# Two attentions and two expert layers on one core: fp32 score tiles of 64 rows in the first attention, two halves of head groups in the second

**Trace summary.** The page is one execution under the profiler, slowest core; times in us unless marked ns, Lnnn a source line. Parts: engine busy times, 40 slices in busy tenths (PEclk is TensorE's granted clock), DMA queues, the critical chain, the costliest instruction groups (busy, mean ns, idle before and its releaser), DMA issues.

```text
span 253.4 us, 4641 instructions
## 1 busy us (share of the span) xinstructions
PE 234.3 (92%) x1380; PEld 180.3 (71%) x1380; DVE 179.5 (71%) x488; ACT 165.8 (65%) x395; POOL 121.5 (48%) x111
## 2 busy tenths in 40 slices
PE   0889999989999999999598999899999999999993
PEld 0568994955878897889375546468878878888872
DVE  5689993597576855699869864567776874756693
ACT  2799999663489677640338489875586576565550
POOL 4703776484047564979300002700797430974540
PEclk9999999999999999999959999999999999999998
DMA  7940000000039908500500000003600005400002
GB/s 212 309 155 1 4 0 3 1 0 3 0 98 287 324 13 215 116 3 1 186 6 3 0 5 3 0 4 84 250 4 0 0 3 173 162 0 0 3 0 83
DMA packets 7060, 17.18 MB, mean 68 GB/s; under 512 B 1483, under 2 KB 2092, under 8 KB 6654
## 3 DMA queue, kind: packets, MB, share of 16 engines
q1 hardware_dynamic: 6814, 16.58, 21.4%
q10 hardware_dynamic: 224, 0.32, 0.4%
HBM read 16.21 MB, written 0.62 MB: 66 GB/s over the span
## 4 chain that ended last, share of the span: by engine, by line
PE 76%; DVE 10%; ACT 7%; issue 3%; POOL 1%; DMA 1%; ACTq 0%; POOLq 0%; DVEq 0%
PE psum L1068 12%; PE psum L1070 11%; PE psum L1069 11%; PE psum L1210 6%; ACT xn L662 4%; DVE neg_max L1037 4%; PE psum L1217 3%; PE psum L1219 3%; PE psum L1218 3%; PE psum L1169 3%; PE psum L1160 3%; PE psum L1290 3%; PE psum L1261 2%; PE psum L1114 2%; PE psum L1138 2%
## 5 line engine op out<-in xcount | busy, mean ns | idle before, releaser
L639 POOL TENSOR_TENSOR act_s<-act_s,spread 128x512 f32<-128x512 f32 x48 | 60.8, 1290 | 45.1 <-DMA spread<-cw 27.0
L1068 PE MATMUL psum<-xT_hi,w_hi 128*128 128x512 f32 x108 | 44.8, 415 | 0.0
L1070 PE MATMUL psum<-xT_hi,w_lo 128*128 128x512 f32 x108 | 42.2, 391 | 0.0
L1069 PE MATMUL psum<-xT_lo,w_hi 128*128 128x512 f32 x108 | 42.2, 390 | 0.0
L732 ACT ACTIVATE act_s<-psum 128x512 f32<-128x512 f32 x54 | 31.2, 597 | 9.9 <-PE psum L1070 6.1
L914 DVE TENSOR_TENSOR q<-psum,q 128x512 fp32r<-128x512 f32 x36 | 24.5, 687 | 12.7 <-ACT q L742 12.4
L742 ACT CAST q<-psum 128x512 fp32r<-128x512 f32 x36 | 21.1, 585 | 18.0 <-PE psum L1219 9.1
L1016 DVE TENSOR_TENSOR psum<-psum,act_s 128x512 f32<-128x512 f32 x36 | 24.3, 693 | 8.3 <-PE psum L1070 4.8
L1037 DVE TENSOR_REDUCE neg_max<-psum 128x2 f32<-128x308 f32 x64 | 26.2, 469 | 3.4 <-PE psum L1245 3.1
L692 ACT ACTIVATE prob<-psum,neg_max 128x154 f32<-128x154 f32 x64 | 24.4, 448 | 4.1 <-DVE neg_max L883 4.0
L1068 PEld LDWEIGHTS psum<-xT_hi,w_hi 128*128 128x128 f32 x108 | 20.3, 188 | 5.8 <-issue 0.8
(11 more groups left out here) (154 smaller groups left out, 522.9 us busy)
## 6 DMA issues: line engine op xcount, KB each, us to landing
spread<-cw SPq DMA_DIRECT2D x16, 256.0 KB, 5.2
spread<-cw SPq DMA_DIRECT2D x8, 512.0 KB, 5.4
w_src<-in_w SPq DMA_DIRECT2D x2, 1152.0 KB, 5.4
w_src<-in_w SPq DMA_DIRECT2D x1, 2304.0 KB, 11.7
w<-in_w SPq DMA_DIRECT2D x1, 576.0 KB, 7.2
X<-in_x SPq DMA_DIRECT2D x2, 256.0 KB, 4.3
wq_src<-in_wq SPq DMA_DIRECT2D x2, 256.0 KB, 4.5
out<-X SPq DMA_DIRECT2D x2, 256.0 KB, 2.0
```

The source lines that it names most:

```text
L639: pool.tensor_tensor(g, g, spread[:, slot, :], ALU.mult).then_inc(weighed, 1)
L1068: pe.matmul(dst, w_hi, m_hi, start=True, stop=False)
L1069: pe.matmul(dst, w_hi, m_lo, start=False, stop=False)
L1070: return pe.matmul(dst, w_lo, m_hi, start=False, stop=True)
```

**Timings so far.**

| | before |
|---|---|
| median of 3 runs | 255.75 us (255.57 to 255.96) |
| the profiled execution's own time | 255.82 us |
| its span in the profile | 253.4 us |
| mean granted clock of TensorE | 0.984 |
| busy: TensorE, its weight loads | 234.3 us, 180.3 us |
| busy: VectorE, ScalarE, GpSimd | 179.5 us, 165.8 us, 121.5 us |

**Task.**

```python
x = x + xattn0(layernorm(x), ctx)   # 8 heads of 64, context of 154 rows of 96 features
x = x + ffn0(layernorm(x))          # 16 experts of 64 (4 of 2 groups chosen), 1 shared of 128
x = x + xattn1(layernorm(x), ctx)   # 16 heads of 8
x = x + ffn1(layernorm(x))          # 8 experts of 256 (2 chosen), 1 shared

# each attention
attn = softmax(einsum('bhsd,bhld->bhsl', q, k) * scale)
out = einsum('bhsl,bhld->bhsd', attn, v) @ Wo
```

**Modification.**

- The scores of the first attention are fp32 products of 64 rows (one head), one head in rows 0 to 63 and the next in rows 64 to 127 by `tile_position`, each into a bank of its own. A `scores` step covers two pairs of heads. Queries and keys are kept as one fp32 copy instead of a high and a low part; ScalarE copies the keys and two of the eight query tiles, VectorE the other six.
- The second attention's maxima, their transposes, their DMA and the exponentials are split into groups 0, 1 and groups 2, 3 of the heads.
- Its keys' and values' weights are loaded ahead of the constants, and its key and value buffers no longer lie where the first attention's are, so they wait for nothing of it.
- TensorE runs three fp32 products of zeros before its first step.
- `product3` uses the high half of the activations in its first two products and waits for the low half before the third. The transposes (`xT`) wait for each tile of 128 tokens.
- All lists of steps and banks are new. `Pool`'s clearing of `k_hi` and VectorE's of `k_lo` are gone.

```diff
-REST_SETS = ((0, 1, 2, 3),)
+REST_SETS = ((0, 1), (2, 3))
...
-        "kT.0 kT.1 xT.2 kT.3 kT.4 q.2 q.1 xT.3 q.4 q.2 score.1 score.3 score.4 vf.0 score.2 q.1 score.3 " +
...
+        "xT.0 kT.1 kT.2 kT.3 kT.0 q.4 q.1 xT.3 q.4 q.1 scores.0.2 scores.1.4 scores.3.5 q.6 q.0 scores.2.7 " +
+        "scores.6.1 vf.0 vf1.3 scores.5.4 scores.0.2 scores.3.7 q.6 q.1 pT.5 pT.6 pT.4 pT.1 pT.0 scores.5.2 " +
...
-        return True
+        return kind != "score"
+    if kind == "scores":
+        return False
+    if kind in ("kT", "q"):
+        return (engine == "ACT") == (kind == "kT" or (step[1] == 0 and step[2] % 2 == 1))
...
-                q_hi = sb("q_hi", [P, B, PAIRS, TOK], F32R, r2)
-                q_lo = sb("q_lo", [P, B, PAIRS, TOK], F32R, r2)
-                k_hi = sb("k_hi", [P, PAIRS, B, 2, CP], F32R, r2)
-                k_lo = sb("k_lo", [P, PAIRS, B, 2, CP], F32R, r2)
+                q0 = sb("q0", [P, B, PAIRS, TOK], F32, r2)
+                k0 = sb("k0", [P, PAIRS, B, CP], F32, r2)
...
+            for r in ROW_PARTS:
+                load(wk1[r, :, :], a["wk1"][r, :, :], "kv1")
+                load(wv1[r, :], a["wv1"][r, :], "kv1")
+            load(ctxT[CD:CD + 1, :, :], a["ctxT"][CD:CD + 1, :, :], "kv1")
...
-                    b = step[1]
-                    wait_moved(sp, ("mT", b))
-                    sp.dma_start(q1[3 * DH1:P:PAD, b, :, :].bitcast(F32), nmT[:, :].bitcast(F32)).then_inc(nm_placed[b], 16)
+                    b, h = step[1:]
+                    wait_moved(sp, ("mT", b, h))
+                    sp.dma_start(q1[3 * DH1:P:PAD, b, 2 * h:2 * h + 2, :].bitcast(F32), nmT[:, h, :].bitcast(F32))\
+                        .then_inc(nm_placed[b][h], 16)
...
-                        ins = act.activation(xn[:, b, t, :], X[:, b * T + t, :], ACT.Identity,
-                                             bias=shift[:, b, t:t + 1], scale=rstd[:, b, t:t + 1])
-                    ins.then_inc(xn_ready, 1)
...
-                    act.wait_ge(cleared0, 2)
-                    for j in range(2):
-                        rows = slice(64 * j, 64 * j + 64)
-                        act.copy(k_hi[rows, p, :, j, :], bank(step)[rows, 0:B * CP].rearrange("p (b c) -> p b c", b=B))\
-                            .then_inc(kT_rounded, 1)
+                    moved(act.copy(k0[:, p, :, :].rearrange("p b c -> p (b c)"), bank(step)[:, 0:B * CP]), step)
                 elif kind == "q":
                     b, p = step[1:]
                     wait_filled(act, step)
-                    act.mul(q_hi[:, b, p, :], bank(step), HEAD_SCALE0).then_inc(q_rounded, 1)
+                    moved(act.mul(q0[:, b, p, :], bank(step), HEAD_SCALE0), step)
...
-                    dve.wait_ge(q_rounded, position[step])
-                    moved(dve.scalar_tensor_tensor(q_lo[:, b, p, :], bank(step), HEAD_SCALE0,
-                                                   q_hi[:, b, p, :].bitcast(F32), ALU.mult, ALU.subtract), step)
+                    wait_filled(dve, step)
+                    moved(dve.tensor_scalar(q0[:, b, p, :], bank(step), HEAD_SCALE0, None, ALU.mult), step)
...
-            def product3(dst, w_hi, w_lo, m_hi, m_lo):
-
-                pe.matmul(dst, w_hi, m_hi, start=True, stop=False)
-                pe.matmul(dst, w_hi, m_lo, start=False, stop=False)
-                return pe.matmul(dst, w_lo, m_hi, start=False, stop=True)
+            def product3(dst, w_hi, w_lo, s, b):
+
+                pe.wait_ge(xT_rounded, position[("xT", s, b)])
+                pe.matmul(dst, w_hi, xT_hi[:, b, :], start=True, stop=False)
+                pe.matmul(dst, w_lo, xT_hi[:, b, :], start=False, stop=False)
+                wait_moved(pe, ("xT", s, b))
+                return pe.matmul(dst, w_hi, xT_lo[:, b, :], start=False, stop=True)
+
+            pe.wait_ge(idle_ready, 1)
+            for n in (TOK, TOK, TOK // 2):
+                pe.matmul(psum[:, 7, 0:n], act_s[:, 0, 0:P], act_s[:, 0, 0:n], start=True, stop=True)
...
-                    pe.wait_ge(xn_ready, position[step])
                     for t in range(T):
+                        pe.wait_ge(xn_ready, T * (position[step] - 1) + t + 1)
                         ins = pe.transpose(bank(step)[:, t * P:(t + 1) * P], xn[:, b, t, :], ident[:, :])
...
-                elif kind == "score":
-
-                    b, t, p = step[1:]
-                    wait_moved(pe, ("q", b, p))
-                    wait_moved(pe, ("kT", p))
-                    c = slice(t * P, (t + 1) * P)
-                    dst = bank(step)[:, 0:2 * CTX].rearrange("p (j c) -> p j c", j=2)
-                    filled(product3(dst, q_hi[:, b, p, c], q_lo[:, b, p, c],
-                                    k_hi[:, p, b, :, 0:CTX], k_lo[:, p, b, :, 0:CTX]), step)
+                    filled(product3(bank(step), wq_hi0[:, c], wq_lo0[:, c], 0, b), step)
+                elif kind == "scores":
+
+                    b, t, pp = step[1:]
+                    keys = [("score", b, t, 2 * pp + j) for j in range(2)]
+                    for key in keys:
+                        wait_bank_free(pe, key)
+                    for m in range(2):
+                        p = 2 * pp + m
+                        wait_moved(pe, ("q", b, p))
+                        wait_moved(pe, ("kT", p))
+                        for j, key in enumerate(keys):
+                            rows = slice(64 * j, 64 * j + 64)
+                            ins = pe.matmul(bank(key)[:, m * CTX:(m + 1) * CTX], q0[rows, b, p, t * P:(t + 1) * P], k0[rows, p, b, 0:CTX],
+                                            start=True, stop=True, skip_group_check=True, tile_position=(64 * j, 0))
+                            if m == 1:
+                                filled(ins, key)
...
-                    for g in range(G1):
+                    b, h = step[1:]
+                    for g in REST_SETS[h]:
                         for half in range(2):
                             wait_moved(pe, ("score1", b, T - 1, g, half))
                     for t in range(T):
-                        ins = pe.transpose(bank(step)[0:H1, t * P:(t + 1) * P],
-                                           neg_max1[:, b, t, :, :].rearrange("p j g -> p (j g)"), ident[:, :])
+                        ins = pe.transpose(bank(step)[0:H1 // 2, t * P:(t + 1) * P],
+                                           neg_max1[:, b, h, t, :, :].rearrange("p j g -> p (j g)"), ident[:, :])
...
-                    pe.wait_ge(nm_placed[b], 16)
+                    pe.wait_ge(nm_placed[b][g // 2], 16)
...
```

More of the change, by code:

```diff
@@ L101, in all_steps @@
     steps.append(("vs",))
-    steps += [("score", b, t, p) for b in batches for t in range(T) for p in range(PAIRS)]
+    steps += [("scores", b, t, pp) for b in batches for t in range(T) for pp in range(PAIRS // 2)]
+    steps += [("score", b, t, s) for b in batches for t in range(T) for s in range(PAIRS)]
     steps += [("norm", b, t) for b in batches for t in range(T)]
@@ L116, in all_steps @@
     steps += [("place_k1", g, j) for g in groups for j in range(4)]
-    for kind in ("vf1", "mT", "onT", "wo1"):
+    for kind in ("vf1", "onT", "wo1"):
         steps += per_batch(kind)
-    steps += [("rest1", b, h) for b in batches for h in range(len(REST_SETS))]
+    for kind in ("mT", "place_max", "rest1"):
+        steps += [(kind, b, h) for b in batches for h in range(2)]
     steps.append(("vs1",))
@@ L122, in all_steps @@
         steps += [(kind, b, g) for b in batches for g in groups]
-    steps += [("score1", b, t, g, half) for b in batches for t in range(T) for g in groups for half in range(2)]
+    steps += [("score1", b, t, g, half) for b in batches for h in range(2) for t in range(T) for g in REST_SETS[h] for half in range(2)]
     steps += [("expR", b, g) for b in batches for g in groups]
@@ L176 @@
-    "DVE":
[L177 to L190, removed]
[25 rows of a table added]
@@ new lines @@
+    "ACT":
+        "split lnB xT lnB kT kT kT kT q xT q " + 16 * "score " +
+        "pT split pT k1 score score score score pT pT k1 score score score pv pv score place_k1 pv pv score " +
+        "score score score split split pT score score score score split lnB xT pT split place_k1 pT pT " +
[3 rows of a table added]
+        "expT expR q1 mT q1 " + 7 * "expT " + "expR expT expR " + 7 * "expT " +
+        "mT split split split expT expT expT expR onT expR expT expT mT expT expT expT lnB expR expR xT " + 8 * "expT " +
+        "route h1 h1 cwT hsplit h1 h1 hsplit onT h1 h1 hsplit h1 hsplit lnB hsplit h1 h1 xT hsplit h1 h1 h1 " +
+        "hsplit hsplit route hsplit hsplit " + 3 * "h1 hsplit h1 " +
+        "cwT hsplit h1 h1 h1 hsplit hsplit hsplit hsplit h1 h1 hsplit h1 " + 3 * "h1 hsplit " +
+        "hsplit hsplit ycopy h1 hsplit h1 h1 h1 h1 hsplit hsplit h1 hsplit hsplit hsplit h1 hsplit hsplit h1 " +
+        "h1 hsplit hsplit hsplit hsplit ycopy ",
@@ new lines @@
+    "DVE":
```

(122 more changed lines are left out.)

44 lines of the change are left out of this document (13 added, 31 removed), and 53 rows, old and new, of the table PROGRAM.

**Forecast.** TensorE was taken to bound the kernel nearly everywhere, with ScalarE a second limit in the first attention. Savings of 3.75 + 1.5 + 3.5 = 8.75 us gave 247.0 us, range 242 to 252.

**Effect.** Faster: a run takes 2.4% less time than it did.

The changed kernel takes 249.58 us (median of 4 runs, 249.10 to 250.26) against 255.86 us of the kernel before in the same session: a ratio of 0.9757, 95% interval 0.9732 to 0.9782, or 6.3 us less. The profiled execution has a span of 247.6 us (253.4 before).

What follows compares the result with a forecast made beforehand.

Steps and rivals of the forecast that it cites:

- 3.75 us of the first attention: First attention: fewer TensorE score and ScalarE cast costs shrink the stage by 3.5 to 4 us, entered as 3.75 us.
- 1.5 us of the start and the normalizations: Start and normalizations: tile-by-tile transposes, no wait for the low half, and a warmed TensorE together save 1.5 us.
- 3.5 us of the second attention: Second attention, 125 to 150 us: halves recover 3.5 of 5.5 us lost to TensorE waits and lowered clock.
- VectorE keeps the rest: Second attention: VectorE, 20.23 us busy of 25 us, keeps what the halves don't recover of the 5.5 us.
- the smaller of two savings: First attention: both engines full, so the stage shrinks by ScalarE's 3.5 us rather than TensorE's 5.2 us.
- its pair from column tiles: First attention: a pair of row-tiled 154-column products takes 0.27 us, scaled from column tiles; 32 pairs take 8.6 us.
- a warmed TensorE: Start: the first products find TensorE already warmed; part of the joint 1.5 us.
- transposes tile by tile: Start and normalizations: transposes begin tile by tile; part of the joint 1.5 us.
- The fear: First attention: row tiles don't overlap, costing 3.5 us more; a second clock dip eats the rest; about 258 us; slower 0.07.

Runs made afterwards that it cites:

- the two made from it: The kernel before with the second attention in halves: first try 255.10 us; with the join of lists mended 252.09 us.
- the four made from it: The changed kernel without warm-up 249.05 us, with long warm-up 248.18 us, with the second attention undivided 260.19 us (first try) and 257.81 us (join mended).

**Why the prediction was right, and which of its terms were not.**

The forecast was 247.0 us with a range of 242 to 252; 249.58 us was measured, 6.3 us less than the kernel before. It summed 3.75 us of the first attention, 1.5 us of the start and the normalizations and 3.5 us of the second attention. The direction, the range and the second attention's term hold; the sum was 2.6 us too much, for two of its terms.

**The main cause is the division of the second attention into two halves of head groups.** The kernel before with this alone, in the order of steps that goes with it, took 252.1 us against 255.9 (ratio 0.984): 3.8 of the 6.3 us, 3.0 to 5.3 by the interval of the ratio. Taken out of the changed kernel it costs more: with all of the change but the halves the kernel took 257.8 us, 8.2 more than the changed kernel, but part of that comes from lists of steps joined from two kernels. From the expert layer's residual sum to the first batch's own, the changed kernel and the kernel before with the halves both take 34.8 us, the kernel before and the changed kernel undivided 38.0 and 37.7. The forecast had 3.5 us from TensorE's idle time and from the lowered granted clock. By these two 4.4 of 8.0 us came back in the stretch (idle from 4.6 to 1.9 us, clock from 0.91 to 0.95 of 38.0 and 34.8 us); the stretch itself is 3.2 us shorter, as more work lies in it. That VectorE keeps the rest was right: it is busy for 32.6 of the 34.8 us.

**That the terms come near the total is in part luck.** The forecast left the expert layers out. The changed kernel leads by 2.3 us when the first attention ends, by 5.2 us when the first expert layer ends, by 8.8 us behind the second attention and by 5.8 us at the end. The 2.9 us in the first expert layer come where TensorE's work there went to other stretches. The last expert layer is 3.0 us longer (74.3 us against 71.3; 73.3 with the halves alone): six more of its matmul records lie in it, which ran ahead before, 1.4 us, 0.4 us more are idle, and its products follow each other at 0.232 us instead of 0.227, 1.2 to 1.5 us. The kernel before with the halves alone keeps the old pace, so it did not come with them; its cause stays open.

**The first attention was mis-sized: 2.3 us instead of 3.75.** The forecast took the smaller of two savings, 5.2 us for TensorE and 3.5 us for ScalarE. ScalarE got its part (busy 32.60 before and 29.15 after, from 13.6 to 47.9 us), but TensorE had less to give. Four fp32 products of 64 rows take 0.72 us. By the untiled fp32 product of 96 rows, 0.86 us for 512 columns, they would take 1.03 us one after the other and 0.52 in perfect pairs; the forecast took its pair from column tiles, which had shown nearly the latter. So row tiles overlapped here only in part, the sixteen steps cost 11.5 instead of 8.6 us, and the saving was 13.8 - 11.5 = 2.3 us. TensorE, busy for 33.19 of these 34.30 us before and for 34.28 after, stayed the limit, and the first attention's last residual sum is 2.3 us earlier (67.1 against 69.4 us). The Trainium skill, page "TensorE: Matmul & The Clock Gate", section "Part 3: Packing small matmuls — row/col tiling", gives four row tiles of 32 rows 3.07 times the speed, where 4 would be perfect. This trace's factor for two tiles of 64 rows is 1.03 / 0.72 = 1.4, further from the ideal. Row tiles as such are not the reason: eight fp32 products of 32 rows, 64 columns wide and with 512 columns streamed, tiled both ways, take 1.04 us in the same kernels, 6.6 times as fast as one after the other. The new products differ from these in having 64 rows, 128 columns of width and 154 streamed; no run here tells which of it counts.

**The start gave nothing: 0.1 us instead of a good part of 1.5.** The forecast counted on a warmed TensorE. The first exponential started at 18.72 us before and at 18.60 after. The three products of zeros end at 5.3 us, the first transposes start at 7.83, and the granted clock from 8 to 14 us is 0.50, 1.2 GHz; the eight records of the key products take 4.3 us. Without the warm-up they take 4.4 us, and the whole kernel takes 0.5% less against the kernel before (ratio 0.971 instead of 0.976, from two sessions). With the warm-up drawn out to the first transposes they take 2.4 us, the first exponential starts at 16.5 us, and the kernel takes 248.2 us (ratio 0.968). The warming was right as an idea, but the gap of 2.56 us behind it undid it: TensorE had come to the full clock at 4.3 us and was back at half of it at 7.7. Drawn out it is worth about 2 us against the short one, but only 0.9 us against none at all (249.05 us in the same session), with intervals that overlap. The Trainium skill, page "TensorE: Matmul & The Clock Gate", section "Part 1: The HAM clock gate", says that the throttled state is the default and that activity releases it: the run without warm-up agrees, its first products are slow though nothing ran before them.

The forecast also counted on transposes tile by tile. They do start 1.4 us earlier (7.83 against 9.20 us), but half of the key products, which the kernel before makes from 5.90 us on while it waits, now come behind them, and the first query product starts 1.2 us later (12.97 against 11.78). Behind the start TensorE's waits for normalized tiles fell from 3.6 us to nothing and the one for a low half from 0.8 us to nothing. With the halves alone, and transposes and products in the old way, they fell to 1.0 us and to nothing; so most of this came with the halves and their order.

**The fear was partly right.** The way to the other side had row tiles that don't overlap at all and a second dip of the clock. The tiles overlapped in part, and a new dip came, at the start and not in the first attention.

The rest of the change, that is fp32 scores with all that goes with them, early keys and values, and the order of the triple products, was measured only by subtraction. Less the 3.8 us of the halves alone, 2.5 of the 6.3 us are left for it, which agrees with the 2.3 us by which the first attention ends earlier. But the kernel with all of the change but the halves took 257.8 us against 255.9, though it was 3.0 us ahead at the end of the first attention. It lost 2.5 us where two lists of steps had to be joined and 2.1 us in the last expert layer, most of it by the slower pace. So what early keys and values are worth by themselves is not settled.

**What to carry to other kernels.**

When all of a stage's work waits for one reduction over everything, divide it so that the first part's consumers start while the second is still reduced; it pays where the engine that bounds the kernel runs dry there, and more if its granted clock falls with the idle time, until another engine bounds the stretch (here VectorE, 32.6 of 34.8 us). Look into the stretch behind it as well, since work that was pulled out of a later stage as filler goes back there. A warm-up that ended 2.56 us before the first real work gained nothing here; look for the gap behind it, compare with no warm-up at all, and do not read its worth from one execution. When row tiles are new in a kernel, their cost can't be taken from column tiles of another shape. Look at the pace of unchanged steps too: 5 ns more for each of 318 records were 1.2 to 1.5 us. In a kernel with hand-made lists, GpSimd's place in the list is part of every experiment: with two splits of weights too early and banks not yet renamed, the kernel before with the halves took 255.1 us instead of 252.1, which hid most of the effect that was sought.

**What the runs showed of the hardware that was not expected.**

- At the start, the granted clock's record said 1.00 in the kernel without warm-up while eight fp32 records of 320 columns took 4.38 us; the same eight took 2.37 us behind a long warm-up with the same 1.00 in the record. The start-to-start time of matmuls is the surer witness there.
- With the same products of zeros at the start, TensorE came to the full clock at 4.3 us in one trace and at 6.7 us in another, and lost it again at 7.7 and at 10.1 us.
- Row tiles of 64 rows, with 154 columns streamed, in fp32 ran 1.4 times as fast as one after the other, where column tiles of 64 columns ran nearly twice as fast (eight products of 512 columns in 3.58 us, against 0.86 us for one alone) and tiles of 32 rows and 64 columns 6.6 times (eight in 1.04 us).
- The same triple products of the last expert layer follow each other at 0.227 us in the kernel before and in the two made from it, and at 0.232 us in the changed kernel and in the four made from it. No run shows why.
